# Group 0's keys projected straight into stacked form, weighted sums in four column groups, and a new order of the products

### What does this kernel compute?

```python
# x: (16, 64, 128)   ctx_1024: (16, 1601, 128)
q = split_heads(query @ Wq.T + bq)          # query = layernorm(x)
k = split_heads(key @ Wk.T + bk)            # key = value = ctx_1024
v = split_heads(value @ Wv.T + bv)
scores = jnp.einsum('bhqd,bhkd->bhqk', q, k) / np.sqrt(HEAD_DIM)
weights = jax.nn.softmax(scores, axis=-1)
out = jnp.einsum('bhqk,bhkd->bhqd', weights, v)
out = out.transpose(0, 2, 1, 3).reshape(b, -1, D_MODEL)
x = x + (out @ Wo.T + bo)
x = _L0_attn_ref(x, ...)                    # Mamba-2 and MLP
x = x + moe(_layernorm(x), ...)
```

### What was edited?

Five things. (1) Slot 0's keys are projected by a second weight matrix whose columns already stand in stacked form (G0 to G3); ScalarE writes the part to be subtracted, VectorE the result, and no DMA stands between them and the maxima of slot 0. Batch 0 is projected in the old form as well (K0), through the ring, for the other groups; its parts are spread in six DMAs over all groups. (2) The weighted sums work on one head at a time: 9 instead of 17 weight columns, 64 instead of 128 moving columns, one column group of the array for each head, 16 products for a round instead of 8; the groups of an example stand side by side in the bank of the sums, so that the bank is copied out three times instead of eight, and the selection needs half its products. (3) The list of work is a new table, and GpSimd has its own new order (experts' high and low parts apart). The spins before slot 0's first shift are 4 and 12, where they were 4 and 6. (4) x comes in one load with the early constants, first on SyncE's queue, and the weights of the queries come on that queue too. (5) Waits that an earlier wait covers are gone.

```diff
...
+VW = HD + 1
...
+TABLE = """
+D12 x K0.0 q0 K0.1 G0 G1 K0.2 K0.3 G2 m m G3 q1 v0.0 v0.1 m m m m v0.2 m m D4 m m D12 t0 v0.3 m S0.0 m
+S0.1 m m m P0.0 m m S0.2 K1.0 P0.1 m t1 P0.2 S0.3 m S1.0 m S1.1 m m P0.3 K1.1 K1.2 S1.2 P1.0 m m
+S1.3 K1.3 m P1.1 P1.2 t2 m m m S2.0 v1.0 m v1.1 v1.2 P1.3 m m S2.1 m P2.0 v1.3 m S2.2 m m P2.1 S2.3
+m t3 m S3.0 m m m S3.1 P2.2 m m S3.2 m P2.3 P3.0 t4 m S3.3 m P3.1 S4.0 S4.1 m m P3.2 P3.3 m m S4.2
+m m P4.0 P4.1 S4.3 m m t5 P4.2 m S5.0 m f0 m S5.1 P4.3 P5.0 m m S5.2 P5.1 m m S5.3 t6 m S6.0 m m
+S6.1 P5.2 m S6.2 P5.3 P6.0 P6.1 t7 S6.3 S7.0 P6.2 m P6.3 S7.1 S7.2 P7.0 m S7.3 P7.1 f1 P7.2 P7.3 f2
+D3 w
+"""
+
+POOL_ORDER = """
...
+s0 s1 h0 l0 s2 h1 l1 h2 a l2 s3 s4 t0 h3 t1 s5 l3 t3 h4 s6 s7 l4 h5 t2 r l5 h6 l6
...
+    for token in TABLE.split():
+        kind, of = token[0], [int(n) for n in token[1:].split(".") if n]
+        if kind == "m":
+            order.append(next(units, None))
+        elif kind == "f":
+            order.append(("f", min(of[0], 1), of[0] // 2))
+        elif kind == "q":
+            order.append(("q", 0, of[0]))
+        else:
+            order.append((kind, *(of + [0, 0])[:2]))
+    order = [what for what in order if what]
+    assert next(units, None) is None
...
+        k_first = sb("k_first", [P, LK], BF16)
+        first_low = sb("first_low", [P, LK], BF16)
+        values = sb("values", [P, BC, NK, H * VW])
...
         def keys_stack(s):
             b, g = slot_of(s)
-            return k_stack[:, b, g, :]
+            return k_stack[:, b, g, :] if s else k_first[:]
 
         def lay_values(copy, o, b, r):
 
             n, m = len(tiles_of(r)), keys_of(tiles_of(r)[-1])
-            to = values[0:m, b, 4 * r:4 * r + n, :].rearrange("p k (g c) -> p (k g) c", c=VW)
-            return copy(to[:, :, 1:VW], o[0:m, 0:P * n].rearrange("p (a c) -> p a c", c=PAIR))
+            to = values[0:m, b, 4 * r:4 * r + n, :].rearrange("p k (h c) -> p (k h) c", c=VW)
+            return copy(to[:, :, 1:VW], o[0:m, 0:P * n].rearrange("p (a c) -> p a c", c=HD))
...
+            at = 2 * P
+            sp.dma_start(early[:], A["early"]).then_inc(s_early, 16)
+            load_ctx(0, at + CH, s_ctx0[0])
+            for c in range(1, NCH):
+                load_ctx(at + c * CH, at + min((c + 1) * CH, LK), s_ctx0[c])
+            sp.dma_start(wq[:], A["wq"]).then_inc(s_wq, 16)
...
+            def first_batch(half):
 
                 ks = slice(0, 2 * CH) if half == 0 else slice(2 * CH, LK)
-                sp.wait_ge(s_ones0, 1)
-                for term, kind in enumerate((k_hi, k_hi, k_lo)):
-                    if kind is k_hi:
-                        sp.wait_ge(s_khi, 2 * half + 2)
-                    else:
-                        sp.wait_ge(s_klo, 2 * half + 2)
-                    sp.dma_start(k_stack[term:P:TERMS, 0, 0, ks], kind[0:P:G, ks]).then_inc(s_first[half], 16)
-
-            def group_stack(g):
-
                 sp.wait_ge(s_ones, 1)
                 for term, kind in enumerate((k_hi, k_hi, k_lo)):
-                    sp.dma_start(k_stack[term:P:TERMS, 0, g, :], kind[g:P:G, :]).then_inc(s_stack[g], 16)
-
-            def batch_stack():
+                    if kind is k_lo:
+                        emptied(sp, ("K", 0, 2 * half + 1))
+                    elif term == 0:
+                        sp.wait_ge(s_khi, 2 * half + 2)
+                    sp.dma_start(k_stack[term:P:TERMS, 0, :, ks], kind[:, ks]).then_inc(s_stack[half], 16)
...
+            first_batch(0)
+            first_batch(1)
+            load_ctx(at + LK, at + LK + 2 * CH, s_ctx1[0])
+            load_ctx(at + LK + 2 * CH, at + 2 * LK, s_ctx1[1])
...
+                    if a == 0 and p == 0:
+                        pe.wait_ge(s_gterms, c + 1)
+                    if a == 1 and i in (0, 4):
+                        pe.wait_ge(s_stack[i // 4], 48)
+                    if (a, i) == (4, 0):
+                        pe.wait_ge(s_stack1, 48)
+                    if a < 2 and i == 0:
...
+                            last = pe.matmul(o[32 * g:32 * g + 32, LQ * what_:LQ * what_ + LQ], sel[:, what_, :],
+                                             osum[:, a, g, :], start=(not what_), stop=True, skip_group_check=True)
...
-            def keys(c):
+            def first_keys(c):
+
                 ks = new_chunk(c)
-                for before in range(c + 1):
-                    pe.wait_ge(s_ctx0[before], 16)
-                pe.matmul(ps[:, SCORE_BANK + c, 0:ks.stop - ks.start], wk, ctx_in[:, 0, ks],
+                keys_loaded(c + 1)
+                pe.matmul(ps[:, SCORE_BANK + c, 0:ks.stop - ks.start], wk_first, ctx_in[:, 0, ks],
                           start=True, stop=True).then_inc(s_keys, 1)
...
-                if r == 0 and s:
-                    pe.wait_ge(s_osum, s)
+                if g == 0:
+                    emptied(pe, ("v", b, r))
+                if r == 0 and s in (G, SLOTS - 1):
+                    pe.wait_ge(s_osum, s // G + s // (SLOTS - 1))
                 for c, k in enumerate(tiles_of(r)):
-                    for p in range(2):
-                        m, at = keys_of(k), 64 * p + 32 * (k % 2)
-                        first = VW * (2 * g + p)
-                        last = pe.matmul(ps[at:at + VW, SUMS_BANK, 0:P], values[0:m, b, k, first:first + VW],
-                                         probs[0:m, n % NPROB, c, P * p:P * p + P], start=(k < 2),
-                                         stop=(k >= NK - 2), skip_group_check=True)
+                    for j in range(4):
+                        m, first = keys_of(k), VW * (4 * g + j)
+                        last = pe.matmul(ps[32 * j:32 * j + VW, SUMS_BANK, LQ * g:LQ * g + LQ],
+                                         values[0:m, b, k, first:first + VW],
+                                         probs[0:m, n % NPROB, c, LQ * j:LQ * j + LQ], start=(k == 0),
+                                         stop=(k == NK - 1), skip_group_check=True)
...
+                o = filled(act, ("K", b, c))
+                if b and c == 0:
+                    act.wait_ge(s_stack[0], 48)
+                    act.wait_ge(s_stack[1], 48)
                 nc.scalar.activation(k_hi[:, ks], o[:, 0:ks.stop - ks.start], ACT.Identity,
                                      bias=vec(V_BK)).then_inc(s_khi, 1)
+
+            def first_keys(c):
+
+                ks = new_chunk(c)
+                act.wait_ge(s_keys, c + 1)
+                nc.scalar.activation(first_low[:, ks], ps[:, SCORE_BANK + c, 0:ks.stop - ks.start], ACT.Identity,
+                                     bias=vec(V_BGL), scale=vec(V_MG)).then_inc(s_glow, 1)
...
-                    if r == ROUNDS - 1:
+                    if r == ROUNDS - 1 and s in (G - 1, SLOTS - 2, SLOTS - 1):
                         b, g = slot_of(s)
+                        first = G - 1 if s == SLOTS - 1 else 0
                         act.wait_ge(s_pv, ROUNDS * (s + 1))
-                        nc.scalar.copy(osum[:, b, g, :], ps[:, SUMS_BANK, 0:P]).then_inc(s_osum, 1)
+                        nc.scalar.copy(osum[:, b, first:g + 1, :].rearrange("p g q -> p (g q)"),
+                                       ps[:, SUMS_BANK, LQ * first:LQ * g + LQ]).then_inc(s_osum, 1)
+                elif what[0] == "G":
+                    first_keys(what[1])
...
+            def first_terms(c):
+
+                ks = new_chunk(c)
+                dve.wait_ge(s_glow, c + 1)
+                dve.scalar_tensor_tensor(out=k_first[:, ks], in0=ps[:, SCORE_BANK + c, 0:ks.stop - ks.start],
+                                         scalar=vec(V_BG), in1=first_low[:, ks], op0=ALU.add,
+                                         op1=ALU.subtract).then_inc(s_gterms, 1)
...
```

More of the change, by code:

```diff
@@ L28 @@
 ROUNDS = (NK + 3) // 4
-VW = PAIR + 1
-PAIRS = H // 2
+VW = HD + 1
 SLOTS = BC * G
@@ L36 @@
 V_LN1W, V_LN1B, V_LN2W, V_LN2B, V_CB, V_D, V_NW, V_FCB, V_BV = 12, 13, 14, 15, 16, 19, 21, 23, 27
-NV = 28
+V_MG, V_BG, V_BGL = 28, 29, 30
+NV = 31
 R_BO, R_PB, R_ALOG, R_DTB = 0, 128, 256, 260
@@ L62, in tiles_of @@
     return range(4 * r, min(4 * r + 4, NK))
-def script():
[L66 to L86, removed]
@@ new lines @@
+S6.1 P5.2 m S6.2 P5.3 P6.0 P6.1 t7 S6.3 S7.0 P6.2 m P6.3 S7.1 S7.2 P7.0 m S7.3 P7.1 f1 P7.2 P7.3 f2
[3 more added lines that the diff above has]
+s0 s1 h0 l0 s2 h1 l1 h2 a l2 s3 s4 t0 h3 t1 s5 l3 t3 h4 s6 s7 l4 h5 t2 r l5 h6 l6
+"""
+def script():
+    units = iter([("m", s, u) for s in range(SLOTS) for u in range(2 * NCH)])
+    order = []
+    for token in TABLE.split():
[10 more added lines that the diff above has]
+    assert next(units, None) is None
@@ L87, in script @@
     return order
 SCRIPT = script()
-RING = [what for what in SCRIPT if what[0] not in "SPD" and what[:2] != ("K", 0)]
+RING = [what for what in SCRIPT if what[0] not in "SPDG"]
 RING_AT = {what: n for n, what in enumerate(RING)}
@@ L112, in sem @@
             return ctx.enter_context(nc.semaphore(name))
-        x = sb("x", [P, P])
```

(159 more changed lines are left out.)

51 lines of the change are left out of this document (12 added, 39 removed).

### What does the profiler show before the change?

One profiled execution on the slowest core, in us unless ns is written; L12 is line 12 of the kernel. 1 busy time (PEld: TensorE's weight loads), 2 busy tenths in 40 slices (PEclk: granted clock), 3 DMA queues, 4 the chain that ended last, 5 costly groups with the idle time before them and its releaser, 6 DMA issues.

```text
span 115.2 us, 3279 instructions; the slowest of 8 cores (111.6 to 115.2 us)
## 1 busy us (share of the span) xinstructions
PE 97.3 (84%) x1247; PEld 66.8 (58%) x1247; DVE 68.4 (59%) x194; ACT 59.8 (52%) x120; POOL 43.3 (38%) x63
## 2 busy tenths in 40 slices
PE   5669897838999998969798977886998898899991
PEld 4246753413257654535354544675987696899991
DVE  5237679554554669886988750243543415888591
ACT  2135820455266858575768478511826172656450
POOL 7266001000730461946195549936392401200000
PEclk9976999975599999999999999999999999999999
DMA  2971158769009799463304130000000000000000
GB/s 50 191 230 51 55 145 235 234 198 347 28 13 393 186 312 279 153 196 147 123 15 122 17 110 3 6 0 0 6 0 0 0 6 0 3 0 6 0 0 26
DMA packets 5023, 11.18 MB, mean 97 GB/s; under 512 B 822, under 2 KB 2174, under 8 KB 4894
## 3 DMA queue, kind: packets, MB, share of 16 engines
q1 hardware_dynamic: 4576, 10.51, 29.5%
q10 hardware_dynamic: 432, 0.47, 1.5%
HBM read 8.45 MB, written 0.07 MB: 74 GB/s over the span
## 4 chain that ended last, share of the span: by engine, by line
PE 53%; DVE 16%; DMA 8%; issue 7%; SPq 6%; ACT 4%; POOL 3%; ACTq 0%; DVEq 0%; POOLq 0%
PE ps L562 9%; DVE half_max L937 6%; PE ps L699 5%; DMA early<-in_early 5%; PE ps L545 5%; SPq L321 4%; PE ps L490 4%; PE ps L500 4%; DMA k_words<-k_lo 3%; PE ps L486 3%; PE ps L532 3%; PE ps L602 2%; PE ps L685 2%; ACT k_hi L742 2%; PE ps L686 2%
## 5 line engine op out<-in xcount | busy, mean ns | idle before, releaser
L937 DVE TENSOR_REDUCE half_max<-ps 128x1 f32<-128x401 f32 x64 | 33.4, 568 | 6.5 <-PE ps L500 6.2
L768 ACT ACTIVATE probs<-ps 128x1024 f32<-128x1024 f32 (+1 forms) x32 | 27.6, 865 | 8.3 <-PE ps L545 7.9
L562 PE MATMUL ps<-probs,values 128*17 128x128 f32 (+1 forms) x416 | 18.5, 281 | 1.2 <-ACT osum L782 1.1
L500 PE MATMUL ps<-k_words,q_m 64*128 64x401 bf16 x64 | 14.5, 347 | 1.2 <-DVE half_max L937 0.8
L394 POOL TENSOR_SCALAR shiftT<-row_max 128x2 bf16<-128x2 f32 x8 | 1.8, 225 | 36.5 <-DVE row_max L942 36.5
L460 PE MATMUL ps<-spin 128*128 128x256 bf16 x93 | 13.4, 292 | 1.8 <-DVE spin L846 1.2
L562 PEld LDWEIGHTS ps<-probs,values 128*17 128x17 f32 (+1 forms) x416 | 9.9, 98 | 6.7 <-issue 6.4
L403 POOL TENSOR_TENSOR w_lo<-wgu,w_hi 128x684 bf16<-128x684 f32 x8 | 11.9, 1487 | 0.6
L545 PE MATMUL ps<-q_sc,k_words 64*128 64x128 bf16 (+1 forms) x208 | 11.7, 224 | 0.1
L460 PEld LDWEIGHTS ps<-spin 128*128 128x128 bf16 x93 | 9.4, 106 | 3.7 <-DVE spin L846 1.2
L835 ACT ACTIVATE gate<-ps,bgu 114x128 f32<-114x128 f32 x24 | 8.1, 367 | 5.6 <-PE ps L691 5.6
(11 more groups left out here) (177 smaller groups left out, 150.1 us busy)
## 6 DMA issues: line engine op xcount, KB each, us to landing
wgu<-in_wgu SPq DMA_DIRECT2D x8, 342.0 KB, 6.6
w<-in_w SPq DMA_DIRECT2D x1, 1368.0 KB
k_words<-k_hi SPq DMA_DIRECT2D x2, 400.2 KB, 3.3
cw_all<-in_cw SPq DMA_DIRECT2D x1, 768.0 KB, 7.6
k_words<-k_hi SPq DMA_DIRECT2D x6, 100.1 KB, 3.1
front<-in_ctx SPq DMA_DIRECT2D x2, 200.5 KB, 6.0
front<-in_ctx SPq DMA_DIRECT2D x1, 401.0 KB, 3.8
k_words<-k_lo SPq DMA_DIRECT2D x1, 400.2 KB, 3.9
```

The costliest lines, as they stand in the source:

```text
L500: last = pe.matmul(o[:, 0:CH], q_m[rows_, b, g].rearrange("p r q -> p (r q)"), keys_stack(a)[rows_, chunk(c)], start=True, stop=True)
L562: last = pe.matmul(ps[at:at + VW, SUMS_BANK, 0:P], values[0:m, b, k, first:first + VW], probs[0:m, n % NPROB, c, P * p:P * p + P], start=( ...
L768: nc.scalar.activation(probs[0:m, n % NPROB, 0:k, :].rearrange("p k (h c) -> p h k c", h=2), ps[0:m, bank:bank + 2, 0:P * k].rearrange("p ...
L937: dve.tensor_reduce(half_max[:, a % 2, p, c:c + 1], o[:, 0:CH], AX.X, ALU.max).then_inc(s_by_dve, 1)
```

### What were the times without the change?

| | |
|---|---|
| time, median of 3 runs | 118.63 us (116.83 to 121.38) |
| profiled execution, its own time | 116.98 us |
| its span, slowest core (core 3) | 115.2 us (cores: 111.6 to 115.2) |
| mean granted clock of core 3 | 0.956 |
| busy: PE, DVE, ACT, POOL | 97.3, 68.4, 59.8, 43.3 us |
| PE matmul instructions | 1247 |

### What did the forecast say?

Bound first by making the stack (copies issued one behind another), from 35 us by TensorE, busy nine tenths. Terms -5 -1.8 -0.6 +3.5 +1.8 and -1 to -2 gave about -3 on 118.6: 115.6 us, range 111.5 to 119.5.

### What happened to the run time?

New time over old: 1.0314, so slower.

| | before | after |
|---|---|---|
| time, median of 10 runs | 118.09 us (116.37 to 121.38) | 121.08 us (120.53 to 124.19) |
| ratio, 95% interval | | 1.0314 [1.0251, 1.0377], slower |
| span, slowest core (core 3 in both) | 115.2 us | 118.2 us |
| busy: PE, DVE, ACT, POOL | 97.3, 68.4, 59.8, 43.3 us | 98.1, 70.7, 61.2, 43.9 us |
| PE matmul instructions | 1247 | 1645 |

What follows compares the result with a forecast made beforehand.

Steps and rivals of the forecast that it cites:

- a list of work in which maxima and sums alternate more evenly: Order of the work list: maxima and weighted sums alternating more evenly was to gain 1 to 2 us.
- The stated way to be slower: Weighted sums: doubled instructions make a round 0.3 us longer, TensorE stays the bound from 35 us, 121.5 us; slower had 0.15.
- the first scores at 20 to 21 us: Front of the kernel: first scores at the same time as before, since four more key products stand ahead of them.
- the shift of slot 1 some 4 to 5 us earlier: Front: slot 1's shift comes 4 to 5 us earlier, about 2 us of that by the clock; -5 in the sum.
- the four added key products: Front, TensorE: batch 0's key products made twice, 2.8 us, counted inside the 20 us before the first scores.
- the copies of keys for the other three groups: Making of the stack: copies issued in six instead of twelve pieces, so the last lands before 20 us.
- five saved waits of 0.28 us for a copy of the sums: Per slot: the wait for the copy of the sums falls away five times, saving about 1.2 us.
- A round of the doubled products: Weighted sums: twice the products of half the columns cost 0.13 us more a round, 3.5 us over some 27 rounds.
- The spins cost nothing, rather than 0.8 us: TensorE: six more spins were to cost 0.8 us.

### Why was the prediction wrong?

The prediction said 115.6 us (111.5 to 119.5), about 3 us faster; the changed kernel took 121.08 us, 3.1% slower.

**The main cause is GpSimd's order against one late load.** The new order puts the high part of expert 3 ahead of the shift of slot 5. That expert's load is issued behind all other weights, at 41.9 us, and lands at 59.3. GpSimd takes its instructions in order, so it stood idle for 11.6 us, and slot 5's shift ran at 61.6 us though its maxima were complete at 52.2. With three PSUM banks in a ring and one list for all engines, TensorE, VectorE and ScalarE stopped as well. With the two loads issued earlier and nothing else touched, the kernel took 113.2 us, 0.955 of the kernel before instead of 1.031. With the same exchange made alone in the kernel before, that one took 121.9 us, 1.036. The Trainium skill ("PSUM — Partial Sum Buffer", section "Engine vs sequencer instructions") says that the queues of ScalarE, VectorE and GpSimd are strict first in, first out. The traces agree: a ready shift waited 9.4 us behind a load that it does not use.

**The step that failed was left out of the sum.** The prediction costed TensorE's list, the copies and the spins, and never costed GpSimd's own new order; it only assumed that a list of work in which maxima and sums alternate more evenly would gain 1 to 2 us. The trace of before held all that was wanted: the high part of expert 3 started at 57.57 us with a wait of 0.18 us for its DMA, so the load lands there, and the shift of slot 5 ran at 56.88, just ahead. Put behind it and one tap product (of the convolution's weights, 0.99 us), the shift can't run before 57.4 + 1.33 + 0.99, about 59.7 us (measured: 61.6 after the change, 59.9 in the old kernel with the exchange). Every microsecond by which the rest gets ahead then becomes waiting at this point. The stated way to be slower, a round of weighted sums 0.3 us longer and 121.5 us in all, was not the one that happened; that its number lies so near the measured one is chance.

**That the front would get faster was right, with sizes off.** The prediction had the first scores at 20 to 21 us and the shift of slot 1 some 4 to 5 us earlier. The first scores came at 23.0 (before: 21.1) and the shift of slot 1 at 26.4 (before: 29.3), 2.9 us earlier. The sum itself was short there: it put the four added key products at 2.8 us, and four at 0.94 us are 3.8. The gain came where it was expected: from 22 to 30 us TensorE was busy 7.8 us at full clock, where it had been busy 5.4 at 0.80 and 0.50. The lead was 5.1 us at the shift of slot 2 (34.0 against 39.0) and 4.6 us at slot 5's maxima. Two smaller slips decided nothing: the copies of keys for the other three groups were nine before and not twelve, and five saved waits of 0.28 us for a copy of the sums are 1.4 us and not 1.2.

**A round of the doubled products takes no longer.** The prediction added 0.13 us for a round, 3.5 us in all, from 31 selection instructions that took 0.68 us. Measured, a round of 32 instructions over 64 columns takes 0.56 to 0.57 us at full clock, as the 16 over 128 did: each of the four column groups still gets 256 columns, and the number of instructions did not show. The Trainium skill ("TensorEngine Tiling (Array Packing)", section "Available Configurations") lists a mode of 128 rows by 32 columns with four tiles. The trace agrees that four work side by side: the round takes 0.28 us for each 1000 columns of its instructions, and two instructions of a float32 key product, 401 columns each over the whole array, take 0.87 us, 1.1 us for each 1000.

**The spins cost nothing, rather than 0.8 us** (which the prediction named but left out of its sum). With ten fewer, and with the two loads issued earlier, the kernel took 113.5 us against 113.2. VectorE frees the bank that TensorE needs next only at about 22.3 us, and TensorE starts its next product at 22.3 to 22.4 either way.

**The change made the transfer later, but not by most of the wait.** The load is issued behind the copies of the second example's keys, and these come later now. On the slowest core it is issued 1.8 us later and lands 1.9 us later (59.3 against 57.4), where slot 5's shift was held up for 9.4. On the eight cores the issue is 1.7 to 4.6 us later; on the core with 4.6, GpSimd had the load without a wait at 53.7 us before and after a wait of 11.2 at 58.1 now. The exchange in the old kernel, with no load touched, shows that the order is enough to cost 3.6%. Early loads by themselves speed nothing up: the kernel before with them took 120.2 us, 1.017 of it.

Freed of the wait by the early loads, the changed kernel is 4.5% faster than the kernel before, where the sum had 2.5%. That the two are near each other is in part luck: the 3.5 us feared for the rounds did not come, and the front gave less than the 4 to 5 us hoped for.

### What carries over to other kernels?

An in-order helper engine is a queue of promises: before an order is changed, write beside each entry when its input lands, and let nothing that the critical engines wait for stand behind an entry whose transfer lands late. When other parts get faster, a load that was just in time becomes late, so its place in the DMA queue has to move with the order; here that was worth 8 to 9 us and moving the urgent work ahead of the wait only about half of it, since the helper's own work then piled up at the end. A busy-time table shows such a wait as a stretch in which all engines are idle at once; the timeline of the least busy engine names it.

### What did the runs show of the hardware that was not expected?

TensorE stops in the middle of two rounds of weighted sums that follow each other, with no semaphore that it waits for: 21 matmul instructions, a gap, then 19. In the changed kernel it does so on six of the eight cores, always at the same instruction, for 0.6 to 2.5 us; on one core there is no such gap, and on one there is a gap of 2.0 us further on. The same gap is in the changed kernel with all of GpSimd's shifts put ahead of the late load (1.78 us on its slowest core) and in the one with the two loads issued earlier. PE's timeline of the changed kernel and, below it, of the one with early loads:

```profile
46.30 0.51 PE L580 MATMUL ps<-probs,values 65*9 65x64 f32 x21
...
47.68 0.51 PE L580 MATMUL ps<-probs,values 128*9 128x64 f32 x19 [0.87 <-issue]
```

```profile
46.68 0.51 PE L582 MATMUL ps<-probs,values 65*9 65x64 f32 x21
...
49.54 0.51 PE L582 MATMUL ps<-probs,values 128*9 128x64 f32 x19 [2.35 <-issue]
```

With ten spins fewer far ahead of it, at 21 us, and the early loads, the gap comes ten instructions later in the program, after 31 and before 9:

```profile
46.66 0.63 PE L582 MATMUL ps<-probs,values 65*9 65x64 f32 x31
48.98 0.33 PE L582 MATMUL ps<-probs,values 128*9 128x64 f32 x9 [1.69 <-issue]
```

So the place goes by how many instructions TensorE has had, and not by what they compute: in all these kernels 591 matmul instructions stand ahead of it. The DMA engines are busy at that time (share 1.02 from 45 to 50 us in the changed kernel, 0.79 with the early loads), and in the three profiles shown a packet of 16 KB on an instruction queue starts at 45.3, 46.8 and 45.9 us, 2.4 to 3.0 us before TensorE goes on. The program has grown from 3279 to 3920 instructions, with 0.24 MB on the two instruction queues where there were 0.20. But growth is not needed: the kernel before with the early loads has a gap of 2.2 and 2.4 us on two of its cores, ahead of slot 4's shift, where the kernel before without them waits 1.07 us for VectorE. Instructions of TensorE that arrive late behind the weights would explain all of this; no run tested it.
